# Attention in eight steps of two groups, and the adapter's scores straight from PSUM to ScalarE's exponential

### What does this kernel compute?

```python
# 32 heads of 16; q, k, v from layernorm(x); the adapter is ctx (16 x 128 x 512)
q = rope(split_heads(h @ Wq)); k = rope(split_heads(h @ Wk)); v = split_heads(h @ Wv)
w = softmax(q @ k.T / sqrt(16) + attention_mask)
a_k = split_heads(ctx @ Wk);  a_v = split_heads(ctx @ Wv)
a = tanh(gate) * softmax(q @ a_k.T / sqrt(16))
x = x + merge_heads(w @ v + a @ a_v) @ Wo
```

### What does the change do?

Two groups are now taken together: the loop has eight steps `u`, each with groups `2u` and `2u + 1`. The scores of the two groups are issued alternately into the two banks, the probabilities of pair `u - 1` are transposed, and the values of pair `u - 2` follow. For the adapter, VectorE writes the negated maximum, and ScalarE takes the exponential of each head from PSUM with that as bias: four instructions of 128x128 in place of one of 128x512 after a subtraction. The scores of the pairs 5 to 7, and those of pair 0 of the next batch, wait for `exp_done` instead of `sub_dve`. The gate is applied by GpSimd, the low half of the stack is written once instead of twice, and the projections are placed anew: self values at step 4, `Wo` at step 5 and adapter values at step 7, the last two after the transposes (`general_late`). `copy_pT` is not touched: it waits for `t_done` of its group and for `pv_done` of the group two before it.

```diff
+            NU = NG // 2
+
+            def pair_of(at, u, lag):
+
+                return (at(1), u - lag) if u >= lag else (at(2), u - lag + NU)
...
+                def gate_half(b, i):
+
+                    hs = slice(16 * i, 16 * i + 16)
+                    pool.wait_ge(norm_done, b.at(4, 3 + i))
+                    nc.gpsimd.tensor_tensor(oad[:, hs, :], oad[:, hs, :],
+                                            bc(tg[:, hs].rearrange("p (h a) -> p h a", a=1), [P, 16, HD]), ALU.mult)\
+                        .then_inc(gated, 1)
+                    pool.wait_ge(gated, b.at(4, 2 * i + 1))
+                    nc.gpsimd.tensor_tensor(o[:, hs, :], o[:, hs, :], oad[:, hs, :], ALU.add).then_inc(gated, 1)
...
                 def exps(b, n):
                     if n < 8:
                         act.wait_ge(sub_pool, b.at(8, n + 1))
+                        nc.scalar.activation(sm4[n % 4][:], sm4[n % 4][:], ACT.Exp).then_inc(exp_done, 1)
                     else:
-                        act.wait_ge(sub_dve, b.at(8, n - 7))
-                    nc.scalar.activation(sm4[n % 4][:], sm4[n % 4][:], ACT.Exp).then_inc(exp_done, 1)
+                        act.wait_ge(s_max2, b.at(8, n - 7))
+                        act.wait_ge(t_done, b.at(NG, n - 3))
+                        for j in range(4):
+                            ins = nc.scalar.activation(sm4[n % 4][:, j, :], bank[BS[n % 2]][:, j * P:(j + 1) * P], ACT.Exp,
+                                                       bias=mx4[n % 4][:, j:j + 1])
+                        ins.then_inc(exp_done, 1)
...
-                    for n in range(NG):
-                        if n == 1 and b0:
+                    for u in range(NU):
+                        b, m = pair_of(at, u, 1)
+                        if b:
+                            exps(b, 2 * m)
+                            exps(b, 2 * m + 1)
...
+                        b, m = pair_of(at, u, 1)
+                        if b:
+                            copy_pT(b, 2 * m)
+                            copy_pT(b, 2 * m + 1)
...
-                        b, m = group(at, n, 3)
-                        if b:
-                            copy_pT(b, m)
...
-                def adapter_max(b, n):
-                    i = n % 4
-                    s = bank[BS[n % 2]][:].rearrange("p (h k) -> p h k", h=4)
-                    dve.wait_ge(s_done, b.at(NG, n + 1))
-                    wait(dve, t_done, b.at(NG, n - 3))
-                    nc.vector.tensor_reduce(mx4[i][:], s, AX, ALU.max).then_inc(s_max2, 1)
-                    dve.wait_ge(s_max2, b.at(8, n - 7))
-                    nc.vector.tensor_tensor(sm4[i][:], s, bc(mx4[i][:].rearrange("p (h a) -> p h a", a=1), [P, 4, P]),
-                                            ALU.subtract).then_inc(sub_dve, 1)
+                    for n in groups:
+                        wait(dve, t_done, b.at(NG, n - 3))
+                        nc.vector.tensor_tensor(sm4[n % 4][:], bank[BS[n % 2]][:].rearrange("p (h k) -> p h k", h=4),
+                                                bc(amask[b.p][:].rearrange("p (a k) -> p a k", a=1), [P, 4, P]), ALU.add)\
+                            .then_inc(s_free, 1)
+                    for n in groups:
+                        dve.wait_ge(s_free, b.at(8, n + 1))
+                        nc.vector.tensor_reduce(mx4[n % 4][:], sm4[n % 4][:], AX, ALU.max).then_inc(s_max, 1)
+
+                def adapter_max(b, u):
+                    groups = (2 * u, 2 * u + 1)
+                    dve.wait_ge(s_done, b.at(NG, 2 * u + 2))
+                    s = [bank[BS[e]][:].rearrange("p (h k) -> p h k", h=4) for e in range(2)]
+                    for n in groups:
+                        wait(dve, t_done, b.at(NG, n - 3))
+                        nc.vector.tensor_reduce(mx4[n % 4][:], s[n % 2], AX, ALU.max, negate=True).then_inc(s_max2, 1)
...
                     ln(nc.vector.reciprocal(rz16[:], g[:, :, HD]))
                     if c < 2:
                         wait(dve, otr_done, b.at(1))
-                        nc.vector.tensor_tensor(o[:, hs, :], g[:, :, 0:HD], rzb, ALU.mult).then_inc(norm_done, 1)
+                        dst = o[:, hs, :]
                     else:
-                        ln(nc.vector.tensor_tensor(rz16[:], rz16[:], tg[:, hs], ALU.mult))
-                        ln(nc.vector.tensor_tensor(oad[:], g[:, :, 0:HD], rzb, ALU.mult))
-                        nc.vector.tensor_tensor(o[:, hs, :], o[:, hs, :], oad[:], ALU.add).then_inc(norm_done, 1)
+                        wait(dve, gated, b.at(4, 2 * c - 6))
+                        dst = oad[:, hs, :]
+                    nc.vector.tensor_tensor(dst, g[:, :, 0:HD], rzb, ALU.mult).then_inc(norm_done, 1)
...
-                    top = stack[j][:, :, 0:2, :] if j == 0 else stack[j][:, :, 0:4:2, :]
-                    bot = stack[j][:, :, 2:4, :] if j == 0 else stack[j][:, :, 1:4:2, :]
-                    nc.vector.tensor_tensor(bot, bc(src.rearrange("p h (a d) -> p h a d", a=1), [P, H, 2, HD]), top,
-                                            ALU.subtract).then_inc(done, 1)
+
+                    at = 2 if j == 0 else 1
+                    nc.vector.tensor_tensor(stack[j][:, :, at, :], src, stack[j][:, :, 0, :], ALU.subtract)\
+                        .then_inc(done, 1)
...
-                def scores(b, n):
-                    u, e = n % 8 // 2, n % 2
-                    rows = slice(64 * e, 64 * e + 64)
-                    if n == 0:
+                def scores(b, u):
+                    if u == 0:
                         pe.wait_ge(st_act, b.at(3, 3))
                         pe.wait_ge(st_dve, b.at(3, 3))
-                    if n < 2:
-                        wait(pe, sub_dve, b.at(8, n - 1))
-                    elif n < 10:
-                        pe.wait_ge(s_free, b.at(8, n - 1))
+                        wait(pe, exp_done, b.at(NG))
+                    elif u <= 4:
+                        pe.wait_ge(s_free, b.at(8, 2 * u))
                     else:
-                        pe.wait_ge(sub_dve, b.at(8, n - 9))
+                        pe.wait_ge(exp_done, b.at(NG, 2 * u))
+
                     for j in range(4):
-                        ins = nc.tensor.matmul(bank[BS[e]][:, j * P:(j + 1) * P], stT[b.p][0][rows, 4 * u + j, :],
-                                               stT[b.p][1 if n < 8 else 2][rows, 4 * u + j, :], start=True, stop=True)
-                    ins.then_inc(s_done, 1)
+                        for e in range(2):
+                            rows = slice(64 * e, 64 * e + 64)
+                            ins = nc.tensor.matmul(bank[BS[e]][:, j * P:(j + 1) * P], stT[b.p][0][rows, 4 * (u % 4) + j, :],
+                                                   stT[b.p][1 if u < 4 else 2][rows, 4 * (u % 4) + j, :],
+                                                   start=True, stop=True)
+                            if j == 3:
+                                ins.then_inc(s_done, 1)
...
-                def turn_stack(b, j, hi, lo, turned):
-                    pe.wait_ge(hi, b.at(1, 1))
-                    pe.wait_ge(lo, b.at(1, 1))
+                def turn_half(b, j, half, turned):
                     flat = stack[j][:].rearrange("p h s d -> p (h s d)")
-                    for half in range(2):
-                        if j == 0 and half:
-                            pe.wait_ge(av_out, b.at(1, 1))
-                        for k in range(8):
-                            ins = nc.tensor.transpose(bank16(BGEN[half], F16)[:, k * P:(k + 1) * P],
-                                                      flat[:, (8 * half + k) * P:(8 * half + k + 1) * P], ident_h[:])
-                        ins.then_inc(turned, 1)
-
-                def general(at, n):
+                    for k in range(8):
+                        ins = nc.tensor.transpose(bank16(BGEN[half], F16)[:, k * P:(k + 1) * P],
+                                                  flat[:, (8 * half + k) * P:(8 * half + k + 1) * P], ident_h[:])
+                    ins.then_inc(turned, 1)
...
-                    if n == 8 and b2:
+                    if u == 4 and b0:
+                        pe.wait_ge(ak_hi, b0.at(1, 1))
+                        pe.wait_ge(ak_lo, b0.at(1, 1))
+                        project(g1, xTp, 2, v_done)
+                    if u == 4 and b2:
                         pe.wait_ge(norm_done, b2.at(4, 4))
+                        pe.wait_ge(gated, b2.at(4, 4))
                         for k in range(KT):
                             ins = nc.tensor.transpose(bank[g0][:, k * P:(k + 1) * P],
                                                       o[:].rearrange("p h d -> p (h d)")[:, k * P:(k + 1) * P], ident_f[:])
...
+                def general_late(at, u):
+
+                    b0, b2 = at(0), at(2)
+                    g0, g1 = BGEN
+                    if u == 5 and b2:
                         pe.wait_ge(otr_hi, b2.at(1, 1))
                         pe.wait_ge(otr_lo, b2.at(1, 1))
```

(186 more changed lines are left out.)

49 lines of the change are left out of this document (15 added, 34 removed).

### What did one profiled run look like?

One profiled execution on the slowest core, in us unless ns is written; L12 is line 12 of the kernel. 1 busy time (PEld: TensorE's weight loads), 2 busy tenths in 40 slices (PEclk: granted clock), 3 DMA queues, 4 the chain that ended last, 5 costly groups with the idle time before them and its releaser, 6 DMA issues. The chain is left out here.

```text
span 1265.4 us, 25688 instructions
## 1 busy us (share of the span) xinstructions
PE 998.9 (79%) x8648; PEld 596.6 (47%) x8648; DVE 932.0 (74%) x1667; ACT 726.3 (57%) x1240; POOL 459.0 (36%) x476
## 2 busy tenths in 40 slices
PE   5660789999768999999999999999999984325640
PEld 3330334444324656565656565656565652315520
DVE  6987688888626888788878887888788883564326
ACT  3647566767426767676767676777677762212420
POOL 1108340000245424543454245434543332443550
PEclk8885899999979999999999999999999986556775
DMA  9930300000092000000000000000000001103459
GB/s 331 372 102 0 101 33 1 0 0 0 1 364 93 12 2 12 12 10 0 10 10 10 0 10 10 10 0 10 10 2 1 2 1 35 67 34 100 148 186 365
DMA packets 49591, 78.12 MB, mean 62 GB/s; under 512 B 4609, under 2 KB 23041, under 8 KB 48513
## 3 DMA queue, kind: packets, MB, share of 16 engines
q1 hardware_dynamic: 43392, 60.65, 13.8%
q0 software_dynamic: 3840, 12.59, 3.1%
q10 hardware_dynamic: 2304, 4.20, 0.9%
HBM read 54.34 MB, written 23.07 MB: 61 GB/s over the span
## 5 line engine op out<-in xcount | busy, mean ns | idle before, releaser
L889 ACT ACTIVATE sm<-sm 128x512 f32<-128x512 f32 x256 | 160.9, 628 | 84.8 <-POOL sm L859 84.0
L894 ACT ACTIVATE pT<-bank 128x512 f32<-128x512 f32 x256 | 152.0, 594 | 62.1 <-PE bank L1124 58.5
L859 POOL TENSOR_TENSOR sm<-sm,mx 128x512 f32<-128x512 f32 x128 | 133.1, 1040 | 129.4 <-DVE mx L988 127.0
L1111 PE MATMUL bank<-ident_f,sm 128*128 128x128 f32 x1024 | 157.7, 277 | 0.3 <-ACT pT L894 0.3
L995 DVE TENSOR_REDUCE mx<-bank 128x4 f32<-128x512 f32 x128 | 88.1, 688 | 72.9 <-PE bank L1103 71.3
L1111 PEld LDWEIGHTS bank<-ident_f,sm 128*128 128x128 f32 x1024 | 119.3, 142 | 22.7 <-issue 1.0
L1124 PE MATMUL bank<-pT,vaug 128*32 128x128 f32 x2048 | 109.3, 286 | 0.0
L837 POOL TENSOR_TENSOR ctxp<-ctxf,ctxp 128x512 f16<-128x512 f32 x16 | 18.6, 1160 | 247.1 <-ACT ctxp L934 247.1
L984 DVE TENSOR_TENSOR sm<-bank,amask 128x512 f32<-128x512 f32 x128 | 87.3, 682 | 22.6 <-PE bank L1103 22.6
L1103 PE MATMUL bank<-stT,stT 64*128 64x128 f16 x1024 | 101.3, 220 | 2.4 <-DVE sm L984 1.5
L997 DVE TENSOR_TENSOR sm<-bank,mx 128x512 f32<-128x512 f32 x128 | 88.5, 691 | 4.4
(11 more groups left out here) (278 smaller groups left out, 2373.7 us busy)
## 6 DMA issues: line engine op xcount, KB each, us to landing
yrows<-nothing SPq DMA_DIRECT2D x32, 256.0 KB, 7.0
attn_w<-yrows SPq DMA_DIRECT2D x16, 512.0 KB, 9.8
moe_raw<-w_dram SPq DMA_DIRECT2D x3, 1536.0 KB, 12.3
x<-x_dram SPq DMA_DIRECT2D x16, 256.0 KB, 6.5
ctxT<-ctxT_dram SPq DMA_DIRECT2D x16, 256.0 KB, 6.7
ctxn<-ctx_dram SPq DMA_DIRECT2D x16, 256.0 KB, 6.1
raw<-ffn_gate_dram SPq DMA_DIRECT2D x4, 1024.0 KB, 9.2
raw<-ffn_up_dram SPq DMA_DIRECT2D x4, 1024.0 KB, 10.2
```

Source lines behind the costliest of these rows:

```text
L859: nc.gpsimd.tensor_tensor(sm4[n % 4][:], sm4[n % 4][:], bc(mx4[n % 4][:].rearrange("p (h a) -> p h a", a=1), [P, 4, P]), ALU.subtract).the ...
L889: nc.scalar.activation(sm4[n % 4][:], sm4[n % 4][:], ACT.Exp).then_inc(exp_done, 1)
L894: nc.scalar.activation(pT[n % 2][:].rearrange("p h q -> p (h q)"), bank[BP[n % 2]][:], ACT.Copy)\
L1111: ins = nc.tensor.transpose(bank[BP[n % 2]][:, j * P:(j + 1) * P], sm4[n % 4][:, j, :], ident_f[:])
```

### How long did it take before?

| | before |
|---|---|
| median of three executions | 1266.11 us |
| profiled execution, its own time | 1267.13 us |
| its span in the trace | 1265.4 us |
| TensorE busy in the span | 998.9 us (79%) |
| VectorE busy | 932.0 us (74%) |
| ScalarE busy | 726.3 us (57%) |
| GpSimd busy | 459.0 us (36%) |
| 680 to 760 us: TensorE, VectorE, ScalarE, GpSimd busy of 80 us | 78.48, 64.95, 56.41, 34.57 us |
| the same stretch: granted TensorE clock | 1.00 |

### Faster or slower?

The edit cost 18.6% of the run time.

The kernel became slower: 1502.41 us (1497.89 to 1503.92) against 1266.15 us, ratio 1.186 (95% interval 1.1835 to 1.1886). The profiled execution has a span of 1502.2 us where it was 1265.4 us, 236.8 us more.

What follows compares the result with a forecast made beforehand. The prediction took TensorE to bound the kernel: 4 to 5 us saved per batch against 10 to 11 us of new waits, net about 6 us over 16 batches, near 99 us more, giving 1365 us (1305 to 1415).

Steps and rivals of the forecast that it cites:

- TensorE bounds the kernel there: In the third layer, one batch takes 42.2 us and TensorE is busy nearly all of it.
- the work taken from VectorE would save nothing: VectorE and GpSimd are off the third layer's limiting path, so subtractions, second low half and gate save nothing by themselves.
- The new ring: Scores of pairs 5 to 7 and next pair 0 wait for ScalarE's exponentials behind copies: 10 to 11 us per batch.
- The size of the waits: Four steps per batch wait for two copies and eight exponentials, about 2.5 us each, plus one copy: 10 to 11 us.
- The 0.36 us taken off for the second group's values: In each wait ahead of the scores, 0.36 us is subtracted for the second group's values, leaving about 2.5 us.
- the sum: Per batch, 4 to 5 us saved against 10 to 11 of waits: net about 6 us slower, near 99 over 16.
- The saving of the pairing and the new order: On TensorE, fewer changes between matmul kinds, maybe overlapping scores, and present waits of about 1.5 us: 4 to 5 us per batch.
- the strongest way to a faster kernel: Scores overlap on both array halves, exponentials cost only 128 columns; waits about 1 us, batch 40, about 1230 us; faster 0.12.

### Why the kernel became slower than predicted

The forecast was 1365 us (1305 to 1415), and 1502.41 came. The main cause of the measured outcome is the place of the adapter's exponentials in ScalarE's order. They release the PSUM banks for the next scores, and they stand behind copies that wait for the last matmuls of TensorE's step; so scores, transposes, values, copies, exponentials and the next scores run one after the other. With the exponentials moved ahead of those copies, and nothing else changed, the kernel took 1255.01 us in place of 1502.41: 247.4 us, more than the whole loss of 236.3.

- That TensorE bounds the kernel there, and that the work taken from VectorE would save nothing, was right. VectorE lost 156.5 us of work while the time rose. And of two kernels without the long waits, the one with the old subtraction on VectorE (846.7 us busy) took 1253.54 us, the one with the exponentials from PSUM moved ahead (772.2 us) 1255.01.
- The new ring, forecast from the order of the waits, was right: the scores wait 63 times for the exponentials, 209.5 us in all. With the adapter's subtraction on VectorE again, so that the scores no longer wait for ScalarE, those waits are gone and the kernel took 1253.54 us.
- The size of the waits was set too low: 10 to 11 us per batch were forecast and 13.1 came (209.5 / 16). Eight short exponentials were put at 1.4 to 2.2 us, with about 2.5 us per wait. They take 2.18, the top of that range: one lasts 0.40 us and each of the other seven adds 0.25. The 0.36 us taken off for the second group's values came to 0.08: the first copy starts 0.56 us after the values, which last 0.64. So the wait is 0.97 for the copies, 2.18, and 0.05 to the next scores, less 0.08: 3.12 us. The Trainium skill's page "ScalarE: Activation LUTs", section "What ACT_TABLE_LOAD costs", gives such an operation a fixed time beside that of its columns, and more time where the bias is an operand of one column. The trace agrees, with 403 ns for an exponential of 128 columns with such a bias, and 272 ns for 128 columns copied without one. At the batch's border the copy of the adapter's values was foreseen, the conversion of the next context (0.52 us) was not, and the wait is 4.12.
- The step that failed is what is not in the sum at all: the forecast put the clock at nothing, and so priced TensorE's work behind the waits as at the full clock. The granted clock of the layer fell from 0.98 (400 to 1080 us before) to 0.84 (420 to 1290 us after), and in 4.5 us behind a wait of 4.12 us it is 0.62. With the waits filled by added matmuls (1445.63 us) the clock stayed at 0.99 (420 to 1040 us), and the four stretches behind the waits took 7.6 us less per batch. With the waits made shorter by the other order, the same 8648 matmuls kept TensorE busy for 927.8 us in place of 1037.9. So the clock costs some 110 to 120 us (the 110.1 us of busy time, or 7.6 times 16), about half as much as the waits themselves. The Trainium skill's page "TensorE: Matmul & The Clock Gate", section "HAM oscillation — how this bites in real kernels", tells of a loop whose waits let the clock fall in every round, so that the slow stretch is paid each time; the trace here agrees, four times per batch.
- The saving of the pairing and the new order was a little above the forecast of 4 to 5 us per batch, which counted 1.5 us of old waits in. With the exponentials moved ahead a batch takes 41.22 us (703.88 to 745.10), of which 4.5 are waits; so TensorE's work is about 36.7 us, 5.5 less than the 42.17 us of a batch before (40.97 of them busy).
- The sum, then: 36.7 of work, 13.1 of waits and 7.6 of slow clock make 57.4 us, and one batch from the middle of the layer measures 57.85, where it was 42.17. The forecast had 48. Of the 9.9 us between, 7.6 are the clock and 2 to 3 the longer waits; the shorter work takes about 1 off again.
- What was named as the strongest way to a faster kernel came half true. The scores do run at the same time on the two halves of the array: eight of them, on two groups of rows, take 0.33 us until the next matmul starts (724.66 to 724.99), as four did before (682.37 to 682.69, 0.32). But the waits, put at about 1 us each for that case, were 3.1 to 4.1.

### What carries over to other kernels?

When an operation takes over the last read of a PSUM bank, follow the order of its engine back from it: what stands ahead of it in that engine's program is now ahead of the next matmuls too. Put the operation that releases a bank ahead of those that wait for the late matmuls of the same step; here one such move was worth 247 us. And price a recurring wait of TensorE twice: its own length, and the stretch at half the clock that can stand behind it; with waits of 3.1 to 4.1 us that cost here about half as much again.

### What was not expected of the hardware?

- Behind each of the five waits shown, of 3.1 to 4.1 us, TensorE ran at 1.2 GHz for a part of its work: in step 7 the matmuls of 512 columns started 0.43 us apart, and 2 us further on 0.21. With the exponentials moved ahead, and waits of 1.1 to 1.7 us in the batch shown, the granted clock of 420 to 1040 us was 0.99. With one exponential per group it was 0.89, and waits of the same length did not cost the same: after 2.21 us, the next 16 transposes of the stack took 1.78 us in one step (709.57) and 1.07 in another (762.79).
- Eight score matmuls, alternately on rows 0 to 63 and 64 to 127 and into two banks, take 0.33 us until the next matmul starts; four on the same rows took 0.32 before. The Trainium skill's page "TensorE: Matmul & The Clock Gate", section "The mechanism", says that matmuls on different row groups overlap; the trace agrees.
- With 56 matmuls more in a batch, TensorE stood still five times ahead of the added matmuls, 16.0 us in all and 3.3 at the longest, waiting for nothing that the profile shows. The kernel with the adapter's softmax as it was, which has no added matmuls, has two such stops ahead of its scores, 6.5 us in all. The DMA queue that the profile lists as `instruction` (q8) moved 83 packets in the first of these kernels and 49 in the second, where it was 31 in the kernel after. That the stops are waits for instructions is a guess from this; it was not tried.
